# Products of constants in TensorE's waits outside the first attention, in a small vision tower

## What was changed

A helper `stay_busy(n, b)` has TensorE multiply the bf16 constants `identb` (128x128) and `cstb[:, 0:512]` (128x512) n times into PSUM bank b, which nothing reads before it is written anew. It is called at nine places, two of which lie in the loop of the second attention and run twice: 193 products in the program, 215 as it runs. In that loop the wait for the turned outputs of the pass before moves ahead of the wait for the spread queries.

```diff
+            def stay_busy(n, b):
+                for _ in range(n):
+                    mm(bank[:, b, :], identb, cstb[:, 0:512])
+
...
             for t in range(3, TILES):
                 project(t)
 
+            stay_busy(8, 6)
             transpose_tiles(1)
...
             i.then_inc(s_rps, 1)
 
+            stay_busy(8, 7)
             pe.wait_ge(s_msk, 1)
...
                 i.then_inc(s_yps, 1)
 
+            stay_busy(44, 6)
             turn_tokens(0, 1)
             fc1(0, 0)
...
                 fc2(j, j % NB)
 
+            stay_busy(55, 2)
             transpose_tiles(2)
...
                 i.then_inc(s1_qps, 1)
+                pe.wait_ge(s1_ot, 2 * b + 1)
+                stay_busy(14, 0)
                 pe.wait_ge(s1_qz, b + 1)
-                pe.wait_ge(s1_ot, 2 * b + 1)
...
                 attend(2 * GR - 1)
+                stay_busy(8, 0)
                 turn_out(1)
...
             i.then_inc(s2_slps, 1)
+            stay_busy(40, 7)
             transpose_tiles(3)
...
             i.then_inc(s2_cps, 1)
+            stay_busy(8, 0)
             pe.wait_ge(s2_d, 1)
...
             i.then_inc(s2_yps, 1)
 
+            stay_busy(8, 2)
             pe.wait_ge(s2_z, 1)
```

## The computation

```python
h = tokens(x)                                    # fake-quantized patch products, class token ahead
h = h + attn0(layernorm(h))                      # 12 heads of 64, top 75% of keys kept per row
h = h + experts(layernorm(h))                    # 16 experts 192->768->192, top 2 per token
h = h + attn1(layernorm(h))                      # 12 heads of 16, softmax
# slot layer
xn = rms_norm(layernorm(h)) ; tok = l2_normalize(xn)
logits = einsum('sd,btd->bst', sl, tok)          # 64 slots
y = einsum('btd,bst->bsd', xn, softmax(logits, -1))
y = gelu(einsum('sio,bsi->bso', fc1, y) + b1)    # own 192x768 weights for each slot
y = einsum('sio,bsi->bso', fc2, y) + b2
h = h + einsum('bsd,bst->btd', y, softmax(logits, -2))
```

## The kernel as it stood

| | |
|---|---|
| time, three runs | 817.64 us median (817.43 to 842.16) |
| profiled execution | 815.07 us, span 813.2 us, mean granted clock 0.743 |
| TensorE products busy | 550.0 us, 68% |
| VectorE, ScalarE, GpSimd busy | 310.9, 222.2, 124.3 us |
| chain that ended last | PE 45%, DMA 20%, DVE 15%, ACT 8% |

### One profiled run, no edit

One profiled execution on the slowest core, in us unless ns is written; L12 is line 12 of the kernel. 1 busy time (PEld: TensorE's weight loads), 2 busy tenths in 40 slices (PEclk: granted clock), 3 DMA queues, 4 the chain that ended last, 5 costly groups with the idle time before them and its releaser, 6 DMA issues.

```text
span 813.2 us, 10685 instructions
## 1 busy us (share of the span) xinstructions
PE 550.0 (68%) x3692; PEld 421.8 (52%) x3692; DVE 310.9 (38%) x1105; ACT 222.2 (27%) x708; POOL 124.3 (15%) x157
## 2 busy tenths in 40 slices
PE   2968687514497862998899347979956755566545
PEld 1735355303386661898889335959944311133323
DVE  6288467998944242011111045643344300010001
ACT  1363655635613310333343121412223000000000
POOL 0041826764810004000000300000000000000000
PEclk9969978655556955899999757955555777877787
DMA  8300000010000196788998110000000499999993
GB/s 207 109 0 1 1 1 1 1 26 6 0 1 0 32 427 181 203 245 221 260 244 240 48 32 1 1 0 0 0 2 0 158 428 428 427 421 422 415 422 150
DMA packets 54522, 117.17 MB, mean 144 GB/s; under 512 B 7484, under 2 KB 36696, under 8 KB 50392
## 3 DMA queue, kind: packets, MB, share of 16 engines
q1 hardware_dynamic: 53592, 115.18, 40.5%
q0 software_dynamic: 896, 1.58, 0.6%
HBM read 111.04 MB, written 5.71 MB: 144 GB/s over the span
## 4 chain that ended last, share of the span: by engine, by line
PE 45%; DMA 20%; DVE 15%; ACT 8%; issue 5%; SPq 4%; POOL 2%; DVEq 0%; POOLq 0%; ACTq 0%
PE bank L602 40%; DMA arena<-in_fc 13%; DMA OT<-expert_rows 6%; ACT arena L1100 3%; PE bank L945 2%; DVE arena L1400 2%; ACT L L1107 1%; POOL expert_rows L589 1%; DVE arena L1476 1%; POOL L L595 1%; DVE L L1676 1%; PE bank L609 1%; PE bank L836 1%; SPq L518 1%; PE bank L690 1%
## 5 line engine op out<-in xcount | busy, mean ns | idle before, releaser
L602 PE MATMUL bank<-arena,L 128*32 128x192 f32 x768 | 50.8, 446 | 36.3 <-DMA arena<-in_fc 36.3
L602 PE MATMUL bank<-arena,v 128*32 128x384 f32 x384 | 44.9, 634 | 34.4 <-DMA arena<-in_fc 34.4
L1211 ACT ACTIVATE OT<-bank,b1c 128x128 f32<-128x128 f32 x138 | 40.6, 365 | 99.9 <-PE bank L602 99.9
L602 PEld LDWEIGHTS bank<-arena,L 128*32 128x32 f32 x768 | 31.6, 151 | 55.2 <-DMA arena<-in_fc 39.1
L602 PEld LDWEIGHTS bank<-arena,v 128*32 128x32 f32 x384 | 14.3, 139 | 65.4 <-DMA arena<-in_fc 38.6
L602 PE MATMUL bank<-arena,qf 64*128 64x257 f32 (+1 forms) x144 | 36.0, 503 | 15.0 <-ACT qf L1055 8.4
L602 PE MATMUL bank<-v,L 96*128 96x257 f32 x96 | 38.8, 552 | 8.9 <-DVE L L1676 8.9
L602 PE MATMUL bank<-xT,wq 96*128 96x128 f32 (+5 forms) x224 | 42.4, 352 | 1.3 <-ACT xT L1055 0.8
L1620 DVE COPY OT<-bank 96x256 f32<-96x256 f32 x23 | 9.7, 421 | 87.4 <-PE bank L836 87.4
L602 PEld LDWEIGHTS bank<-xT,wq 96*128 96x128 f32 (+1 forms) x224 | 36.9, 220 | 7.8 <-issue 2.4
L602 PE MATMUL bank<-PT,v 128*64 128x128 f32 x192 | 20.2, 344 | 30.7 <-ACT PT L1055 30.7
(11 more groups left out here) (316 smaller groups left out, 1107.7 us busy)
## 6 DMA issues: line engine op xcount, KB each, us to landing
arena<-in_fc SPq DMA_DIRECT2D x64, 1152.0 KB, 11.5
v<-in_w1e SPq DMA_DIRECT2D x12, 576.0 KB, 4.8
w2e<-in_w2e SPq DMA_DIRECT2D x12, 576.0 KB, 5.5
L<-in_w1e SPq DMA_DIRECT2D x11, 576.0 KB, 4.8
neg<-in_w2e SPq DMA_DIRECT2D x11, 576.0 KB, 5.9
expert_rows<-hb SPq DMA_DIRECT2D x1, 2208.0 KB, 13.1
OT<-expert_rows SPq DMA_DIRECT2D x23, 96.0 KB, 5.1
expert_out<-neg SPq DMA_DIRECT2D x23, 96.0 KB, 2.5
```

The costliest lines, as they stand in the source:

```text
L602: return nc.tensor.matmul(o, l, r, start=start, stop=stop, **kw)
L1211: nc.scalar.activation(hT[n % 2][:, m, :], bank[:, 2 * (n % 2) + m // 3, (m % 3) * P:(m % 3 + 1) * P], ACT.Gelu, bias=b1c[:, n, m:m + 1]). ...
```

## A guess before measuring

The prediction took TensorE on the chain of waits, at half clock after idling, as the bound. Savings by place, less about 2 us for fillers ahead of short waits, came to 38 us: 817.6 - 38 = 779; it gave 778 us, range 763 to 796.

## Measured

Faster: a run takes 3.7% less time than it did.

The changed kernel takes 787.06 us, the median of four runs (783.42 to 789.47); the kernel before takes 817.53 us beside it. The ratio is 0.9628, with a 95% interval of 0.9590 to 0.9666: 30.5 us less. Of the runs of the kernel before, single ones lie up to 842 us, and the comparison leaves them out.

The account below looks back on a forecast made before the run.

Parts of the forecast that it names:

- the main term: Second pass of the second attention: 48 us at half clock become about 25, saving 23 us.
- three smaller terms: Router's rank products perhaps 2 us, first expert tile 2.5 us, slot logits and what follows 8 less 3 us.
- Runs at half clock because it stood idle before: TensorE on the chain of waits, as in the second attention: clock 1.00 in the first pass, 0.50 in the second.
- The clock fell in the gaps between the passes: Second attention: TensorE loses its clock waiting for the turned output, then 4.5 us for the spread queries.
- The start of the first pass: Second attention, first pass, which had lost its clock in the wait for its queries: saves 4 us.
- the query projection: Projections of queries for the second pass of the second attention: save 1.7 us.
- the last projection: Projection after the second attention: saves 2 us.
- such places: Fillers ahead of short waits: cost about 2 us.
- The eight fillers cover only part of a 5.4 us wait, so perhaps 2 of 4.5 us: Router's rank products, 9.06 us at half clock: perhaps 2 of 4.5 us saved.
- First expert tile: 2.5: First expert tile, behind added fillers: saves 2.5 us.
- Slot logits and what follows: 8 less 3: Slot logits (7.79 us) up to the weight stream: saves 8 us, less 3 of fillers that outlast their wait.
- The rival, that the clock doesn't come back under the fillers: Second pass and elsewhere: fillers cost 0.45 us each, some outlast waits by some 10 us; about 827 us; slower chance 0.03.

## Looking back

### Why the prediction was right where it was, and where it was wrong

The forecast was 778 us (763 to 796), faster by over 2%; the change gave 787.06 us against 817.53 us, ratio 0.9628. The direction and the range held, and so did the main term, the full clock in the second pass of the second attention. The way the clock was lost and kept there was forecast in part wrongly, and three smaller terms, 9.5 us together, weren't paid out. The price of a filler, one of the added products of constants, was met: 0.23 us at full clock and 0.45 at half were forecast, and 13 recorded in a row took 2.97 us and 7 took 3.10.

**The main cause: the clock of the second attention.** Forecast: the second pass, 48 us at 0.50, becomes about 25 us, and saves 23. Measured between its first scores and its last products: 47.95 us before, 25.80 us after, 22.1 us less, with the granted clock at 1.00. That the fillers of the loop are the cause of the outcome is shown from both sides. With them alone the kernel took 790.0 us, with the fillers outside the loop alone 816.5 us (three of four runs between 816.2 and 817.6, one at 795.6), against 817.5 to 818.0 us of the kernel before. With nothing but the 14 products ahead of the wait for the spread queries it took 789.1 us.

**"Runs at half clock because it stood idle before", "The clock fell in the gaps between the passes": right ahead of the first pass, wrong ahead of the second.** In the kernel before, the clock fell at 498.2 us, in the empty wait of 4.5 us ahead of the first pass. Ahead of the second it fell at 532.4 us, in the query projection, when TensorE had stood idle for 0.94 us and was busy again, and the long wait only began 3 us later. With the 14 products alone it fell at 522.5 us, inside the last products of the first pass with TensorE busy, and rose at 529.4 us, at the end of the query projection and just before the fillers began. In all four traces with wide fillers in the loop the clock was at 1.00 when the 14 products began, in both passes, and at 1.00 when the wait ended. So what they are shown to do there is to keep the clock through the wait. What 14 products do in that place to a clock that is still at 0.50, as it was in the kernel before, stands in no trace. Nor do the runs part the fillers of the first pass from those of the second: that the earlier ones also move the point at which the clock falls and rises between the passes isn't excluded.

**The start of the first pass, the query projection and the last projection.** Forecast 4, 1.7 and 2 us; measured 3.5, 1.7 and 1.9. The fillers ahead of the turned output cost 0.5 us in each pass in this trace, where 2 us had been set aside for such places. They didn't keep the clock dependably: in the kernel with the loop's fillers alone and in the one with 52 products ahead of the expert tiles, it fell before them, they ran at 0.50, and the way from the last products of the first pass to the first scores of the second took 13.2 us, against 9.9 in the changed kernel, 12.1 with the 14 alone and 11.1 before. Without those 8, and without every filler outside the loop, the time was 789.1 us beside 790.0, so they weren't needed.

**"The eight fillers cover only part of a 5.4 us wait, so perhaps 2 of 4.5 us": wrong.** The rank products took 9.05 us in place of 9.06. The clock was at 0.50 in all of the 5 us from 287 to 292, in which the eight fillers lie; they were busy for 3.34 us of it, didn't raise the clock, and left 1.9 us of the wait. A burst that was short and covered the wait in part gave nothing here.

**"First expert tile: 2.5": wrong, as the term needs the 44 products to reach to the end of the wait.** The clock did rise under them, at 312 us. But they ended 2.16 us ahead of the tokens, the clock fell again at 322.2 us, 0.3 us after the tokens had arrived, and both first tiles ran their first layer in 5.49 us. In the kernel before, the second one already took 2.94 us. The stage became 0.3 us longer. With 52 products the idle time was 0.39 us, both tiles took 2.94 us, and the stage was 4.3 us shorter (147.3 against 151.6 us), so for the tiles the idea was right and its length was missed. That stage varies by itself: with the loop's fillers alone it took 154.1 us (318.11 to 472.19), with the 14 alone 150.1 (316.96 to 467.06), and with narrow products in their place 156.6 (320.16 to 476.77), all without a filler ahead of it. The tiles' own 5.1 us are shown; that the stage gained 4.3 rests on one trace.

**"Slot logits and what follows: 8 less 3": only 0.3 us came.** The 40 fillers ahead of the slots did their part: from the end of the projection to the end of the logits 25.15 us became 22.48, 2.7 us less, and the logits themselves took 4.16 us in place of 7.79. Behind them 36 narrow products (64 columns) took 5.65 us in place of 6.21, and the clock fell to 0.50 at 598.7 us, while they ran, so that the next eight fillers took 3.5 us on the chain (602.15 to 605.62) at half clock. The two calls behind the logits lost what the 40 had won: without them the way from the logits to the end of the first ring of slot weights took 19.0 us in place of 21.4, where it was 19.1 before the change.

**No gain at the entry of the second attention: right.** The 55 fillers ended at about 465 us, the clock fell, and the transposes at 476 us began at half clock; the stretch brought 0.1 us.

**The rival, that the clock doesn't come back under the fillers: excluded for long bursts of wide products, not tested in the loop, true for narrow ones.** In the changed kernel the clock rose under the 44 products ahead of the expert tiles, at 312 us, and under the 40 ahead of the slots, at 581.6 us; both bursts had begun at 0.50. The Trainium skill says in TensorE: Matmul & The Clock Gate, section "What's actually happening", that "the default state is throttled, and activity releases the throttle". By that, the 44 and the 40 products should raise the clock, and the trace agrees. With 28 products of 16 f32 columns in place of the 14 wide ones the trace doesn't: in the one traced execution, of 852.7 us (the median was 827.3), the clock fell at 505.4 us in the middle of the first burst, and it stayed at 0.50 through the second, in which TensorE was busy for 11.80 of 11.80 us. A share of busy time in the profile doesn't tell whether the clock will rise: the second pass of the kernel before was busy for 13.00 of 13.00 us at 0.50. Whether it is the width of the products or their type that counts isn't separated.

**Not explained by the change:** 1.9 us of the 31.6 between the two spans were there when the first attention ended, which is the same code, and 1.2 us came in the stream of the slot weights, for which nothing was forecast. The terms of the forecast add up to 38.2 us, which leaves 779.4, and 778 was given, without a reason for the rest. Why the second pass of the kernel before stayed at 0.50 for 48 us, while the first got its clock back within 9 us on the same work, stays open. That one run without the fillers of the loop took 795.6 us would fit chance; it has no trace.

### What to carry to other kernels

Look for stretches where TensorE is busy at a granted clock of 0.50, and find the microsecond at which the clock fell and rose ahead of them, in stretches of 1 us or less. With the 14 products alone the row from 526 to 530 us reads 0.58 and holds projection and fillers alike; the short stretches put the rise ahead of the fillers. One burst of 14 wide bf16 products in a wait of 4 us, run twice, was worth 29 us (818.0 to 789.1 us), as a long stretch of f32 products of 257, 128 and 16 columns followed that held a high clock, but didn't dependably raise it. Make the burst of wide products and have it last until close to the wait's end: the clock fell after 2.2 us of idle time behind one, and not after 1.3 and 0.4 us behind others, which is three places and no threshold. Leave out bursts where little work at the higher clock follows: they cost their own time. When the fillers' effect is summed up, count the idle time that is left behind them, not the share of the wait that they cover.

### What the runs showed of the hardware that wasn't expected

The clock fell from 1.00 to 0.50 with TensorE busy. It did so in an unbroken stream of products with 16 columns (busy 4.00 of 4.00 us, mean clock 0.55), inside the last sixteen such products of a pass in three traces (at 522.5 and 560.1 us with the 14 products alone, at 527.1 us with the loop's fillers alone, at 521.6 us with 52 products ahead of the expert tiles), and in the 36 products of 64 columns behind the slot logits, which had a wait of 0.9 us ahead of them. In the changed kernel, on the same code, it held through the last products of the first pass.

The loop's own mix of 257, 128 and 16 columns held 1.00 for 25 us when a pass began there. When a pass began at 0.50, it stayed there for 48 us in the second pass of the kernel before, and came back after 9 us in the first. So the same code runs at one of two speeds, 2.15 us or 4.17 us from one step to the next; which of them follows from what comes ahead only in part.
